# A ring of 32 places for gathered tiles instead of 16, used by all four edge passes of a graph network

### Which function is being tuned?

```python
def gatv2_layer(x, src, dst, Wl, bl, Wr, br, att, bias):      # twice in the first layer
    xl = x @ Wl + bl
    xr = x @ Wr + br
    xj = xl[src]
    e = jax.nn.leaky_relu(xj + xr[dst], NEG_SLOPE)
    logits = e @ att
    m = jax.ops.segment_max(logits, dst, num_segments=n)
    ex = jnp.exp(logits - m[dst])
    denom = jax.ops.segment_sum(ex, dst, num_segments=n)
    alpha = ex / (denom[dst] + EPS)
    return jax.ops.segment_sum(alpha[:, None] * xj, dst, num_segments=n) + bias
...
x = _layernorm(x + _L0_gnn_ref(x, edge_index, ...), axis=-1)   # two passes, one head, 128 features
x = _layernorm(x + _L1_gnn_ref(x, edge_index, ...), axis=-1)   # summed over sources, by scatter
x = _layernorm(x + _L2_gnn_ref(x, edge_index, ...), axis=-1)   # one scalar score for each edge
x = _layernorm(x + _L3_gnn_ref(x, edge_index, ...), axis=-1)   # eight heads of 16 features
```

### What was edited?

The ring has 32 places, and a gather waits for the side sums of seven chunks back in place of three. E3 gathers each tile once into the ring, too, and SyncE copies it from there to the steps; its tables and values are those of the other passes, with eight step tables a group. The ring now begins in the room of the parameters of the dense stages. The one-hot rows of a group's slot `u` lie on the five partitions from 32u on, where all four slots shared partitions 0 to 4 before, and the constants they are multiplied with are there four times. The one-partition rows of offsets have a tensor of their own, `row_sb`.

```diff
@@ -172,6 +172,8 @@
     TC = G + NCH
+    RING = 2 * G
+    LAG = RING // CH - 1
 
...
@@ -184,10 +186,10 @@
     R1, R8 = RC + 2 * G + 1, RC + 8 * (3 * G + 1)
-    RS = R1 + G + 2 * NCH
+    RS, RS8 = R1 + G + 2 * NCH, R8 + G + 2 * NCH
     row_tab1 = dram("row_tab1", (NG, RS))
+    row_tab8 = dram("row_tab8", (NG, RS8))
     tile_tab = dram("tile_tab", (NG, P, TC), I32)
-    row_tab8 = dram("row_tab8", (NG, R8))
     gather_a = dram("gather_a", (NB * P, P))
...
@@ -217,19 +219,20 @@
         oh_e = sb("oh_e", [P, 8, P])
-        mixed_sb = sb("tile_rows", [P, 2 * CH * AW + U * R8])
-        xw = mixed_sb[:, 0:2 * CH * AW].rearrange("p (a b) -> p a b", a=2)
-        row_sb8 = mixed_sb[0:1, 2 * CH * AW:].rearrange("o (u k) -> o u k", u=U)
-        row_sb1 = mixed_sb[0:1, 2 * CH * AW + U * (R8 - RS):].rearrange("o (u k) -> o u k", u=U)
-        tile_rows = lambda width: mixed_sb[:, 0:G * width].rearrange("p (t f) -> p t f", f=width)
-        assert G * (P + 1) <= 2 * CH * AW + U * (R8 - RS)
+        mixed_sb = sb("param", [P, 12 * P + 24 * P + 2 * CH * AW])
+        param = mixed_sb[:, 0:12 * P]
+        xw = mixed_sb[:, 36 * P:].rearrange("p (a b) -> p a b", a=2)
+        tile_rows = lambda L: mixed_sb[:, (4 if L.wide else 12) * P:][:, 0:RING * L.width].rearrange("p (t f) -> p t f", f=L.width)
+        assert RING * (P + 1) <= 24 * P + 2 * CH * AW
         tile_sb = sb("tile_sb", [P, 2 * U, TC], I32)
...
         dump_row = sb("dump_row", [P, 1])
-        oh_rows = sb("oh_rows", [5, U, G * P], BF16)
+        oh_rows = sb("oh_rows", [P, G * P], BF16)
+        onehot_rows = lambda u, lo, n: oh_rows[32 * u:32 * u + 5, lo:lo + n]
+        onehot_w = lambda u: oh_w[32 * u:32 * u + 5, :]
         step_sb = sb("step_sb", [P, U, 3 * P + 2])
-        param = sb("param", [P, 12 * P])
+        row_sb = sb("row_sb", [1, U, RS8])
         att = sb("att", [P, P])
...
@@ -320,11 +322,11 @@
         FETCHED = 8 * NGT * CH * NCH
-        fetched.append([(sem, n + FETCHED) for sem, n in fetched[0]])
+        fetched += [[(sem, n + FETCHED) for sem, n in pair] for pair in fetched]
         tile_src = lambda c: masked[:, c % 2, :].bitcast(I32)
...
         oh_e_flat = oh_e[:, :, :].rearrange("p a b -> p (a b)")
-        starts = oh_e_flat[:, 0:NG * NCH + NCH - 1]
+        starts = oh_e_flat[:, 0:NG * NCH + LAG]
         tile_out = lambda c: oh_e_flat[:, 4 * P + c % 2 * GC * TC:4 * P + (c % 2 + 1) * GC * TC].bitcast(I32).rearrange("p (g k) -> p g k", k=TC)
...
@@ -501,14 +504,14 @@
             w.wait_ge(own.so_far())
-            e.wait_ge(consts_in, 16 * 6)
+            e.wait_ge(consts_in, 16 * (5 + U))
             own.did(e.tensor_tensor(keyc, fb, snum, ALU.add))
...
             w.wait_ge(key_copied.at(SC - 1))
-            e.memset(starts[:, 0:NCH - 1], 1.0)
-            e.tensor_copy(starts[:, NCH - 1:], view(key, [(CH, NG * NCH)])).then_inc(starts_kept.sem, 1)
+            e.memset(starts[:, 0:LAG], 1.0)
+            e.tensor_scalar(starts[:, LAG:], view(key, [(CH, NG * NCH)]), 1.0, None, ALU.max).then_inc(starts_kept.sem, 1)
             for c in range(SC):
...
@@ -565,13 +568,14 @@
             w.wait_ge(own.so_far())
-            own.did(e.tensor_single_scalar(row1[:, R1:R1 + G].bitcast(I32), tile_i, G - 1, ALU.bitwise_and))
+            own.did(e.tensor_single_scalar(row1[:, R1:R1 + G].bitcast(I32), tile_i, RING - 1, ALU.bitwise_and))
             own.did(e.tensor_single_scalar(evens, view(tile_i[:, CH - 1:], [(CH, NCH)]), 3, ALU.arith_shift_right))
...
             w.wait_ge(own.so_far())
+            own.did(e.tensor_copy(row8[:, R8:RS8], row1[:, R1:RS]))
             own.did(e.tensor_copy(row8[:, 0:RC], row1[:, 0:RC]))
...
@@ -653,22 +657,17 @@
 
-            def __init__(self, src_rows, heads, vector, saved, staged=None):
+            def __init__(self, src_rows, heads, vector, saved, fetched):
                 self.src_rows, self.heads, self.vector, self.saved = src_rows, heads, vector, saved
...
                 self.SW = 3 * P + 2 if heads > 1 else 2 * P + 2
-                self.staged = staged is not None
-                self.rw = R8 if heads > 1 else RS if self.staged else R1
-                self.row_ring = row_sb8 if heads > 1 else row_sb1
-                if self.staged:
-                    self.fetched = staged
-                    self.cols = counts.landing("tile_columns_in", U, 1, NG)
-                    self.gat = [counts.landing(name, 2, CH, NG) for name in ("residual_saved", "table_saved", "nodes_in", "step_rows_saved")]
-                else:
-                    self.gat = [counts.landing(f"rows_in_chunk{c}_slot", U, CH, NG) for c in range(NCH)]
+                self.rw, self.at = (RS8, R8) if heads > 1 else (RS, R1)
+                self.fetched = fetched
+                self.cols = counts.landing("tile_columns_in", U, 1, NG)
+                self.gat = [counts.landing(name, 2, CH, NG) for name in ("residual_saved", "table_saved", "nodes_in", "step_rows_saved")]
                 self.row_tab = row_tab8 if heads > 1 else row_tab1
...
@@ -741,9 +726,9 @@
 
-        def sp_staged(e, L):
-            w = On(e, anchor)
-            ring = tile_rows(L.width)
+        def sp_edges(e, L):
+            w = On(e, anchor)
+            ring = tile_rows(L)
 
...
@@ -751,9 +736,10 @@
                 e.dma_start(edge_sb[:, u, :], edge_tab[bass.ds(i, 1), :, :].rearrange("o p k -> (o p) k")).then_inc(sem, 16)
-                e.dma_start(oh_rows[0:3, u, :], onehot_tab[:, bass.ds(i * (G * P), G * P)]).then_inc(sem, 16)
-                e.dma_start(L.row_ring[0:1, u, 0:L.rw], L.row_tab[bass.ds(i, 1), :]).then_inc(sem, 16)
-                e.dma_start(step_sb[0:G, u, 0:L.SW], step_tab[bass.ds(i * G, G), 0:L.SW]).then_inc(sem, 16)
+                e.dma_start(oh_rows[32 * u:32 * u + 3, :], onehot_tab[:, bass.ds(i * (G * P), G * P)]).then_inc(sem, 16)
+                e.dma_start(row_sb[0:1, u, 0:L.rw], L.row_tab[bass.ds(i, 1), :]).then_inc(sem, 16)
+                for hd in range(L.heads):
+                    e.dma_start(step_sb[hd * G:(hd + 1) * G, u, 0:L.SW], step_tab[bass.ds(i * G, G), 0:L.SW]).then_inc(sem, 16)
 
...
@@ -765,8 +751,8 @@
                 w.hold_ge(L.tab.at(it))
-                row = L.row_ring[0:1, u, R1:RS].bitcast(I32)
-                place = step_values(e, mybir.EngineType.SP, row[:, 0:G], 0, G - 1)
+                row = row_sb[0:1, u, L.at:L.rw].bitcast(I32)
+                place = step_values(e, mybir.EngineType.SP, row[:, 0:G], 0, RING - 1)
                 even = step_values(e, mybir.EngineType.SP, row[:, G:G + NCH], 0, FETCHED)
...
@@ -807,26 +793,10 @@
                     for g in range(c * CH, (c + 1) * CH):
-                        e.indirect_dma_start(ring[:, g, :], None, L.src_rows,
+                        e.indirect_dma_start(ring[:, (it.n * G + g) % RING, :], None, L.src_rows,
                                              bass.IndirectOffsetOnAxis(ap=tile_sb[:, u, g:g + 1], axis=0)
...
             turns(e, NGT, 0, turn, per=2 * U)
-
-        def pool_edges(e, L):
-            w = On(e, anchor)
-            w.wait_ge(L.opened.at(0))
-
-            def turn(it):
-                u = it.slot()
-                w.hold_ge(L.tab.at(it))
-                for c in range(NCH):
-                    w.hold_ge(L.block.at(it, c, lag=U))
-                    for g in range(c * CH, (c + 1) * CH):
-                        w.hold_ge(L.side.at(it, g - LEAD) if g >= LEAD else L.side.at(it, g + G - LEAD, lag=1))
-                        e.indirect_dma_start(rows[:, u, g, 0:L.width], None, L.src_rows,
-                                             bass.IndirectOffsetOnAxis(ap=edge_sb[:, u, g:g + 1].bitcast(I32), axis=0)
-                                             ).then_inc(L.gat[c].sem(it), 16)
-            turns(e, NG, 0, turn)
 
...
@@ -841,13 +811,12 @@
                 w.wait_ge(L.onehot_t.at(it, c - 1, lag) if c else L.onehot_t.at(it, NCH - 1, lag + 1))
-                e.matmul(bank[0][:, :], oh_w[:, :], oh_rows[:, it.slot(lag), c * CH * P:(c + 1) * CH * P],
+                e.matmul(bank[0][:, :], onehot_w(it.slot(lag)), onehot_rows(it.slot(lag), c * CH * P, CH * P),
                          start=True, stop=True).then_inc(L.dist.sem, 1)
...
                 w.wait_ge(L.onehot_t.at(it, c))
-                if L.vector or L.staged:
-                    w.wait_ge(L.gat[c].at(it))
+                w.wait_ge(L.gat[c].at(it))
                 if L.vector:
...
@@ -882,7 +851,7 @@
                     g = c * CH + k
-                    ins = e.matmul(bank[7][:, k * P:(k + 1) * P], oh_rows[:, it.slot(lag), g * P:(g + 1) * P], oh_w[:, :],
+                    ins = e.matmul(bank[7][:, k * P:(k + 1) * P], onehot_rows(it.slot(lag), g * P, P), onehot_w(it.slot(lag)),
                                    start=True, stop=True)
...
@@ -1131,17 +1100,17 @@
                     w.wait_ge(L.row.at(it, lag=1))
-                    e.tensor_tensor_scan(carry[:, 0:heads * (G + 1)], L.row_ring[0:1, s1, RC:L.FC0],
```

(57 more changed lines are left out.)

### What does the profiler show before the change?

The page is one execution under the profiler, slowest core; times in us unless marked ns, Lnnn a source line. Parts: engine busy times, 40 slices in busy tenths (PEclk is TensorE's granted clock), DMA queues, the critical chain, the costliest instruction groups (busy, mean ns, idle before and its releaser), DMA issues.

```text
span 16032.7 us, 299550 instructions
## 1 busy us (share of the span) xinstructions
PE 11492.3 (72%) x62330; PEld 9269.8 (58%) x62330; DVE 7947.6 (50%) x29141; ACT 5557.3 (35%) x14144; POOL 9152.4 (57%) x8305
## 2 busy tenths in 40 slices
PE   5667766767676777888888866666666776666775
PEld 4555555655555656666666655555555555555554
DVE  6444444544444455555555552222222466666666
ACT  2333333333333334333333342222222432222223
POOL 3555555445555555888888864444444345555554
PEclk6777777777777776676767675555555688888777
DMA  4222222242222222444444453222222221111111
GB/s 104 75 75 77 76 77 75 74 140 77 75 77 76 76 77 56 39 39 39 39 39 39 39 109 77 74 74 75 74 74 75 70 57 48 46 47 48 48 48 55
DMA packets 1579256, 1065.44 MB, mean 66 GB/s; under 512 B 398605, under 2 KB 1465734, under 8 KB 1578206
## 3 DMA queue, kind: packets, MB, share of 16 engines
q0 software_dynamic: 444224, 531.11, 17.8%
q1 hardware_dynamic: 1133982, 524.88, 12.0%
HBM read 533.77 MB, written 193.21 MB: 45 GB/s over the span
## 4 chain that ended last, share of the span: by engine, by line
PE 21%; issue 17%; SPq 13%; DMA 10%; DVE 5%; another core or an unknown queue 5%; POOL 4%; ACT 2%; DVEq 1%; POOLq 0%; ACTq 0%
DMA scatter_s<-dst_side 8%; SPq L778 6%; PE bank L876 4%; PE bank L860 3%; SPq L739 3%; PE bank L861 3%; POOL tile_rows L810 2%; PE bank L1336 2%; POOL scatter_s L1303 2%; PE bank L863 2%; SPq L143 1%; PE bank L1342 1%; PE bank L1351 1%; DMA rows<-tile_rows 1%
## 5 line engine op out<-in xcount | busy, mean ns | idle before, releaser
L1303 POOL DMA_INDIRECT scatter_s<-dst_side x1664 | 2566.8, 1543 | 552.4 <-issue 457.8
L1075 DVE SCALAR_TENSOR_TENSOR agg<-agg,rescale,bank 128x130 f32 x4992 | 1682.1, 337 | 2277.2 <-PE bank L876 1031.4
L963 ACT ACTIVATE oh_e<-bank,weight,minus_w 128x128 f32<-128x128 f32 x4992 | 1876.4, 457 | 2563.5 <-remote 987.4
L861 PE MATMUL bank<-rows,ident 128*128 128x128 f32 x9984 | 2388.6, 328 | 56.5 <-issue 54.8
L810 POOL DMA_INDIRECT tile_rows<-gather_b,tile_sb x1568 | 1555.4, 992 | 1483.8 <-PE bank L861 800.2
L810 POOL DMA_INDIRECT tile_rows<-gather_a,tile_sb x1568 | 1554.6, 991 | 1389.9 <-PE bank L861 783.7
L826 POOL DMA_INDIRECT rows<-gather_c,edge_sb x1664 | 1641.2, 986 | 1227.3 <-PE bank L861 663.6
L810 POOL DMA_INDIRECT tile_rows<-gather_s,tile_sb x1568 | 1479.9, 944 | 1496.6 <-PE bank L863 963.7
L876 PE MATMUL bank<-rows,oh_e 128*128 128x130 f32 x9984 | 2041.3, 363 | 328.5 <-ACT oh_e L963 243.7
L860 PE MATMUL bank<-dst_side,oh_t 128*128 x4992 | 1343.7, 360 | 1062.7 <-DMA rows<-tile_rows 692.2
L876 PEld LDWEIGHTS bank<-rows,oh_e 128*128 128x128 f32 x9984 | 1743.5, 257 | 609.3 <-issue 297.4
(11 more groups left out here) (361 smaller groups left out, 19423.0 us busy)
## 6 DMA issues: line engine op xcount, KB each, us to landing
rows<-tile_rows SPq DMA_DIRECT2D x3328, 64.0 KB
rows<-tile_rows SPq DMA_DIRECT2D x1664, 64.5 KB
scatter_s<-dst_side POOLq DMA_INDIRECT x1664
rows<-gather_c,edge_sb POOLq DMA_INDIRECT x1664
rows<-scatter_s SPq DMA_DIRECT2D x56, 455.0 KB
tile_rows<-gather_a,tile_sb POOLq DMA_INDIRECT x1568
tile_rows<-gather_b,tile_sb POOLq DMA_INDIRECT x1568
tile_rows<-gather_s,tile_sb POOLq DMA_INDIRECT x1568
```

The costliest lines, as they stand in the source:

```text
L861: e.matmul(o, ident[:, :], rows[:, it.slot(), g, 0:P], start=False, stop=True).then_inc(L.side.sem, 1)
L963: e.activation(oh_e[:, g % 8, :], bank[7][:, (g % CH) * P:(g % CH + 1) * P], ACT.Relu, bias=weight[:, it.slot(2, 2), g:g + 1], scale=minus ...
L1075: e.scalar_tensor_tensor(old, old, rescale[:, it.slot(2, 2), g:g + 1], sum_bank(g)[:, (g % 2) * AW:(g % 2) * AW + L.aw], ALU.mult, ALU.add ...
L1303: e.indirect_dma_start(scatter_s[k], bass.IndirectOffsetOnAxis(ap=S_.target[:, it.slot(1), g:g + 1], axis=0), S_.summed[:, g % 8, :], None ...
```

### How fast was the old version?

| what | value |
|---|---|
| time, median of 3 runs | 16045.14 us (16025.29 to 16071.23) |
| profiled execution | 16034.56 us, its span 16032.7 us |
| mean granted TensorE clock | 0.709 |
| busy share of the span | PE 72%, DVE 50%, ACT 35%, POOL 57% |
| gathers in 4500:5300 (E1) | 430 of the pass's 1568 |
| gathers in 10500:11300 (E2) | 419 of 1568 |
| gathers in 13800:14600 (E3) | 463 of 1664 |
| mean granted clock in 3200:6000, 9500:12400, 12900:15900 | 0.77, 0.52, 0.80 |

### What happened to the run time?

The kernel now needs 2.2% more time.

The changed kernel takes 16392.25 us (16368.16 to 16455.55) against 16044.23 us (16015.6 to 16071.23) of the kernel before: 1.0224 times, 95% interval 1.0206 to 1.0242. It is slower by some 350 us; about 600 us less were forecast.

A forecast was written before the change was run, and what follows sets the result against it. The prediction took the loop closed by the ring (gathers, SyncE's copies, TensorE) to bound the three one-head passes. 855 us gained there less 260 lost in the eight-head pass gave about 600 us less, 15,450 us, range 15,000 to 15,850.

The forecast's parts named there:

- SyncE is not full, and some 11 us of a turn go into waiting for tiles: Ring passes: 8 copies issued in 5.56 us, yet a turn's 16 took 22.36, so some 11 us were waiting.
- GpSimd waits for TensorE to free a place, so the ring closes the loop: One-head passes: gathers wait for TensorE to free places, 212.9 us in the second window; 32 places would stop this binding.
- The forecast gain of 855 us for the three passes: One-head passes: two thirds, two thirds and half of TensorE's wait come back: 350, 340 and 165 us.
- The first pass's term: First one-head pass: 2,900 us x 0.182 x 2/3, a gain of 350 us.
- The pass with eight heads has little to gain and pays: Eight-head pass: TensorE waits only 7.2 of 800 us for rows; added copies and loads on SyncE cost 260 us.
- The composition I gave: Eight-head pass: SyncE's tables, copies and loads come to some 22 to 25 us of a 28 us turn.
- The 2.5 us a turn: Eight-head pass: the loss put on each turn for SyncE's added work, 104 x 2.5 = 260 us.
- The rival: Tables and sums, not the ring, already paced the copies: about 16,370 us; chance of ending slower 0.11.
- Both prices: In the slower case, ring passes give back under 100 us; the eight-head pass loses 4 us a turn, 420 us.

### Why was the prediction wrong?

**The main cause.** SyncE's instruction stream was already full in the three one-head passes and paced them before the change. In the second of them its instructions took 28.2 of the 28.5 us of a turn (a turn is one group of 16 steps; 1.3 us of the 28.2 are gaps of up to 1 us before a semaphore), and real waiting, gaps of over 1 us before a semaphore, was 0.3 us. The list of waits of SyncE's queue in 4500:5300 of the kernel before has two rows, 7.8 of 800 us in all:

```profile
SPq L145 <- DMA tile_rows<-gather_b,tile_sb: 5.8, 9, 0.7
SPq L145 <- DVE agg L1075: 2.0, 2, 1.0
```

This list belongs to the profile of the kernel before, so it spoke against the prediction before any run. A larger ring can't help a full SyncE; shorter work can: with SyncE's loads of values made shorter by a new place in their row, and all else as in the changed kernel, the three passes fell from 8985 to 8736 us. The pass with eight heads was not under that limit: SyncE there waited 19.7 of 27.75 us for VectorE's sums. With the ring it got 16 copies, three loads and the register instructions around them, its turn came to 29.97 us with 1.1 us of waiting, and the pass with it: 2886 became 3117 us. With this pass alone taken off the ring again the kernel took 16,153 us in place of 16,392 (1.0092 and 1.0224 times the kernel before), and the pass 2,883.

**SyncE is not full, and some 11 us of a turn go into waiting for tiles.** This is the step that failed, and all else hung on it. I took 16 copies at 0.7 us off a stretch of 22.36 us and called the rest waiting. The trace's single instructions of that very stretch, up to the next table, 23.5 us in all, show 11.0 us from copies, 5.7 us from three loads of values, 3.5 us from five register and semaphore instructions of over 0.6 us, 3.3 us from 40 quick ones, and no wait of over 1 us, where I had put 11 us of waiting. A merged timeline row of issues hides the loads and register instructions between them.

**GpSimd waits for TensorE to free a place, so the ring closes the loop.** In the one-head pass GpSimd's wait was 212.9 of 800 us before and 237.4 after, with twice the places. A producer that is faster than the next stage fills any ring and then waits at it. With 16 places in the changed kernel the time was 16,343 us, with 32 it was 16,392 (1.0198 and 1.0224 times the kernel before): the second 16 places are worth nothing. The forecast gain of 855 us for the three passes came out as a loss of 98. (The first pass's term used a share of 0.182; its wait of 151.2 of 800 us is 0.189, which would make the term some 365 in place of 350 us.)

**The pass with eight heads has little to gain and pays.** Direction and size were right: 260 us forecast, 231 measured. The composition I gave, 22 to 25 us of work in a 28 us turn, was too low; it was 28.8 us, of which 7.9 us are slow register and semaphore instructions that were not in the count. The 2.5 us a turn followed from no sum, so that they came near the measured 2.2 is in part luck.

**The rival came true in its time only.** The prediction gave a chance of 0.11 to a time of about 16,370 us, for the case that tables and sums, not the ring, already paced the copies. The reason was wrong for the one-head passes: SyncE waits there under 0.4 us a turn for anything, and issuing tables is some 2 of its 28 us. Both prices were off, in opposite directions: the pass with eight heads lost 2.2 us a turn and not 4, and the one-head passes lost 98 us where it gave them up to 100 us of gain. That the sum came within 25 us of the measured time is luck.

**The other 98 us.** In the one-head passes SyncE reads 16, 4 and 4 values into registers each turn. They begin at word 65 of a row. Before, rows lay 89 words apart, and at one slot in four the loads were short (1.46 us for 16 values, 3.5 to 3.8 at the others). The change puts rows 448 words apart, so all four slots are long, and a turn's loads went from 4.7 to 5.6 us in the second pass. The same widening made TensorE's and VectorE's loads short, from 3.1 to 3.5 us a turn to 1.1 to 1.3, and the passes show no gain from it. With SyncE's values moved to word 72 its loads were all short, 2.1 us a turn, and the three passes took 8736 in place of 8985 us. So shorter loads gave back about a quarter of what they were cut by; at that rate the 0.9 us a turn that the change added are worth some 65 of the 98 us, an estimate. That the longer loads are all of the 98 us isn't shown: with 16 places, and the same long loads, the three passes lost 48 us, in one profiled execution. The 18 us between the second and the third pass are not explained either.

**Why cuts of SyncE's work give back a part only.** In the second pass of the changed kernel 24% of its register and semaphore instructions that began beside a gather of GpSimd took over 0.6 us to the start of the next, of the others 1.5%. With every other gather left out, such instructions fell to about half, and the one-head passes fell from 28.6 to 28.9 us a turn to 23.4 to 24.5. So SyncE's time is stretched by GpSimd's gathers. What in a gather does it stays open; it is not the bytes, as half of them at the same number of packets left the slow instructions at 34.9 in 100 us. With loads made 3.5 us a turn shorter the slow instructions rose from 7.15 to 8.82 us and the turn fell by 0.9: the freed time beside the gathers went to instructions that get slow there. This last step is read from the traces, not tried by itself.

The Trainium skill says on Perfetto Trace Analysis, "What 'DMA-bound' means", that a DMA sequencer is the limit where the issuing engine's track is solid DMA slices. Here issuing was only some 10 of 28.5 us and SyncE the limit all the same, so the measurement widens that rule: loads and register instructions count as well. The Trainium skill, on the same page, "Sequencer-only Instruction (DRAIN, etc)", says that the start which the profiler reports for such an instruction is when its semaphores are satisfied. For SyncE's semaphore instructions the trace agrees: where SyncE waited for sums before the change, in the pass with eight heads, 19.7 us stand as a gap ahead of the semaphore instruction and not within any.

### What carries over to other kernels?

A queue whose issues look sparse can be full: count every instruction of the issuing engine over one turn, loads and register arithmetic included, before calling the rest waiting. A producer that waits for room in a ring and a consumer that waits for data both point at the stage between them; give that stage less to do before giving the ring more room. Before a stage is moved onto a shared issuing engine, compare its turn with that engine's turn elsewhere: SyncE took 28.5 us of the one-head passes' turn for nearly the same work, and the pass to be moved had 27.75.

### What did the runs show of the hardware?

- Register and semaphore instructions of SyncE, mostly under 0.1 us each to the start of the next, often took about 0.7 us while GpSimd issued gathers: over 0.6 us were 830 of 3439 beside a gather and 35 of 2388 apart from any. Leaving out every other gather took these from 34.6 to 16.4 in 100 us; leaving out half of the gathers' bytes at the same count of packets left 34.9.
- A load of 16 values into registers took 1.1 to 1.5 us from some places of a row and mostly 3.4 to 3.9 us from others; four values took 0.30 or 0.87 us. Starts at words 0, 16, 72 and 424 of rows 448 words apart were short, at word 65 long. The Trainium skill, on DMA: Bandwidth & Descriptors, "Latency and other measured facts", gives a load a floor of about 600 ns; the 0.30 us here are below that, and the measurement decides.
- A gather of 64 rows took GpSimd 0.90 us, one of 128 rows 0.94 us, with the same number of packets.
